# An mLSTM cell between two low-rank FFNs: the state's share of the numerator in three float32r passes instead of one float32 product

**Profile.** How to read it: one execution, slowest core, us unless ns; L and a number is a source line. 1 busy time by engine, 2 the same in 40 slices (tenths; PEclk the granted TensorE clock), 3 DMA queues, 4 the chain that set the end, 5 groups by cost and what they waited for, 6 DMA issues and landing times. The chain is left out here.

```text
span 2035.0 us, 36748 instructions
## 1 busy us (share of the span) xinstructions
PE 1980.6 (97%) x11520; PEld 1681.7 (83%) x11520; DVE 1678.0 (82%) x3301; ACT 1229.3 (60%) x2444; POOL 585.2 (29%) x655
## 2 busy tenths in 40 slices
PE   6999999997999999999999999999997999999998
PEld 4788888886988888888988888888885777777777
DVE  7888888875888888888888888888887888888875
ACT  5878888784544444453544444444543877778776
POOL 3212222201242424242433434242423221222210
PEclk9999999999999999999999999999997999999999
DMA  4544444444555565656464655656563244444431
GB/s 165 119 104 122 115 115 122 103 112 142 160 168 179 151 186 155 183 159 178 151 176 153 172 169 156 185 153 184 157 188 112 83 104 104 116 113 121 103 83 63
DMA packets 339136, 284.00 MB, mean 140 GB/s; under 512 B 246960, under 2 KB 255680, under 8 KB 327184
## 3 DMA queue, kind: packets, MB, share of 16 engines
q1 hardware_dynamic: 333584, 273.55, 47.7%
q10 hardware_dynamic: 5328, 9.52, 1.5%
q0 software_dynamic: 176, 0.34, 0.0%
HBM read 169.83 MB, written 84.15 MB: 125 GB/s over the span
## 5 line engine op out<-in xcount | busy, mean ns | idle before, releaser
L455 DVE TENSOR_TENSOR ffn_h_lo<-ffn_hb,ffn_h_hi 128x512 fp32r<-128x512 f32 x512 | 351.1, 686 | 87.8 <-ACT ffn_h_hi L360 76.1
L356 ACT ACTIVATE ffn_hb<-ffn_hb,w_b 128x512 f32<-128x512 f32 x512 | 336.7, 658 | 70.1 <-PE ffn_hb L496 60.5
L360 ACT ACTIVATE ffn_h_hi<-ffn_hb 128x512 fp32r<-128x512 f32 x512 | 307.0, 600 | 16.2
L897 ACT ACTIVATE cell_wt<-cell_wt,cell_cols 128x128 f32<-128x128 f32 x512 | 159.5, 392 | 27.3 <-DVE cell_wt L1070 27.3
L301 POOL TENSOR_TENSOR ffn_veps<-ffn_mv,ln_eps 128x4 f32<-128x4 f32 x30 | 6.1, 204 | 581.7 <-DVE ffn_mv L385 581.7
L802 POOL TENSOR_TENSOR cell_state_bd<-cell_state,w_head_mask 128x260 f32<-128x260 f32 x126 | 76.8, 631 | 294.3 <-DVE cell_state L1109 261.8
L1264 PE MATMUL cell_wb<-vo_hi,cell_xt_hi 128*128 128x512 f32 x384 | 158.0, 412 | 0.8 <-ACT cell_og L877 0.7
L1266 PE MATMUL cell_wb<-vo_lo,cell_xt_hi 128*128 128x512 f32 x384 | 150.9, 393 | 0.0
L1265 PE MATMUL cell_wb<-vo_hi,cell_xt_lo 128*128 128x512 f32 x384 | 150.0, 391 | 0.0
L1264 PE MATMUL cell_wb<-cell_xt_hi,qk_hi 128*128 128x256 f32 x512 | 143.0, 279 | 0.0
L1266 PE MATMUL cell_wb<-cell_xt_lo,qk_hi 128*128 128x256 f32 x512 | 142.7, 279 | 0.0
(11 more groups left out here) (198 smaller groups left out, 5860.9 us busy)
## 6 DMA issues: line engine op xcount, KB each, us to landing
cell_d_wide<-cell_d_scratch SPq DMA_DIRECT2D x32, 1024.0 KB, 5.3
ffn_moved<-ffn_xn SPq DMA_DIRECT2D x448, 64.0 KB, 2.3
cell_k_stack<-cell_k_scratch SPq DMA_DIRECT2D x96, 256.0 KB, 6.0
cell_q_stack<-cell_q_scratch SPq DMA_DIRECT2D x96, 256.0 KB, 8.2
x_after_ffn<-out_buffer SPq DMA_DIRECT2D x16, 1024.0 KB, 3.8
x_first<-x_after_ffn SPq DMA_DIRECT2D x32, 512.0 KB, 9.2
out_buffer<-x_after_ffn SPq DMA_DIRECT2D x32, 512.0 KB, 4.1
cell_q_scratch<-cell_q_parts SPq DMA_DIRECT2D x32, 512.0 KB, 2.8
```

The lines of the kernel that those rows point to most:

```text
L356: nc.scalar.activation(bank[:, :], bank[:, :], ACT.Gelu_apprx_tanh, bias=b1[:, j:j + 1]).then_inc(gelu_done, 1)
L360: nc.scalar.activation(h_hi[:, j % RING], bank[:, :], ACT.Copy).then_inc(h_hi_done, 1)
L455: nc.vector.tensor_tensor(h_lo[:, j % RING], h_bank[j % RING][:, :], as_f32(h_hi[:, j % RING]), ALU.subtract)\
L897: last = nc.scalar.activation(wt[:, g, j, c], wt[:, g, j, c], ACT.Exp, bias=cols[:, n.parity, c, r:r + 1])
```

**Old kernel.**

| What | Value |
|---|---|
| time, median of 3 executions | 2034.9 us |
| the profiled execution: its own time / its span | 2036.78 us / 2035.0 us |
| busy over the span: TensorE, VectorE, ScalarE, GpSimd | 97%, 82%, 60%, 29% |
| the stretch 600.00 to 930.00 us, inside the cell: TensorE, VectorE, ScalarE, GpSimd busy | 330.00, 284.27, 152.22, 118.49 us; granted TensorE clock 1.00 |
| one step, 950.72 to 983.73 us: the same | 33.01, 28.78, 15.23, 11.86 us |
| float32 state products (line 1378) | 518.8 to 1546.6 us, 256 records: 128 products, each recorded as two |
| in that step: ScalarE ends `og_finish` of the first chunk (line 881) | 955.87 + 0.62 us |
| VectorE waits for the root in `gated` of the first chunk | 0.50 us, until 959.55 |
| VectorE begins `normalise` of the second chunk, after 0.25 us idle | 961.46 us |
| VectorE waits before the last `residual` of a step | 0.70 us, until 974.04 |

**Task.**

```python
x = x + 0.5 * ffn(layernorm(x))          # x: 8 x 1024 x 512, float32
x = x + mlstm(layernorm(x))              # the part that is changed
x = x + 0.5 * ffn(layernorm(x))

def step(carry, inp):                    # mlstm: 8 heads, 32 key and 64 value columns each
    C, n, m = carry
    m_new = maximum(f_t + m, i_t)
    f_act, i_act = exp(f_t + m - m_new), exp(i_t - m_new)
    C = f_act * C + i_act * outer(k_t, v_t)
    n = f_act * n + i_act * k_t
    num = (q_t * qk_scale) @ C
    qn = (q_t * qk_scale) . n
    h_t = num / (maximum(abs(qn), exp(-m_new)) + 1e-6)
    return (C, n, m_new), h_t
# h is normalised over 512, scaled, gated by sigmoid(x @ Wog.T), multiplied by Wout.T
```

**Modification.** The state and the decayed queries are each split into a float32r high part (ScalarE copies) and a low part (a subtraction: GpSimd for the state, VectorE for q). GpSimd spreads both parts of the state block-diagonally. TensorE does three float32r passes per group in place of the float32 product. q is decayed in place in `q_s`; `k_w`, `q_d` lose their double buffers and `log_f` lies in `gate_sum`.

```diff
--- before.py
+++ after.py
@@ -628,14 +628,14 @@
 
         q_stack, k_stack = sb("q_stack", [3 * DK, HG, G, TOK], F32R), sb("k_stack", [3 * DK, HG, G, TOK], F32R)
         q_scratch, k_scratch = (nc.dram_tensor(f"cell_{k}_scratch", [2, HG * DK, G * TOK], F32, kind="Internal").ap() for k in "qk")
-        q_d = sb("q_d", [P, 2, G, TOK])
+        q_d_hi, q_d_lo = sb("q_d_hi", [P, G, TOK], F32R), sb("q_d_lo", [P, G, TOK], F32R)
         k_t = sb("k_t", [P, G, TOK])
-        k_w = sb("k_w", [P, 2, 2, H * DK])
+        k_w = sb("k_w", [P, 2, H * DK])
         v1 = sb("v1", [P, 2, 2, H, DV1])
         og = sb("og", [P, 2, D])
         gate, gate_sum = sb("gate", [H, 2, TOK]), sb("gate_sum", [GATES, TOK])
         m_run = sb("m_run", [H, TOK + 1])
-        log_f, d_sum = sb("log_f", [H, TOK]), sb("d_sum", [H, TOK])
+        log_f, d_sum = gate_sum[0:H, :], sb("d_sum", [H, TOK])
         zeros = sb("zeros", [H, 1])
         rows = sb("rows", [96, TOK])
         cols = sb("cols", [P, 2, 2, ROWS])
@@ -643,7 +643,8 @@
         e_last = sb("e_last", [P, 2, H])
         e_d = sb("e_d", [P, 2, G, TOK])
         state, new_part = sb("state", [P, G, DV1]), sb("new_part", [P, 2, G, DV1])
-        state_bd = sb("state_bd", [P, G, HG, DV1])
+        state_hi, state_lo = sb("state_hi", [P, G, DV1], F32R), sb("state_lo", [P, G, DV1], F32R)
+        bd_hi, bd_lo = sb("bd_hi", [P, G, HG, DV1], F32R), sb("bd_lo", [P, G, HG, DV1], F32R)
         den, rden = sb("den", [P, G, HG]), sb("rden", [P, G, HG])
         h, ho = sb("h", [P, D]), sb("ho", [P, D])
         h_stats, h_mv, h_veps, h_rstd = sb("h_stats", [P, 6]), sb("h_mv", [P, 2]), sb("h_veps", [P, 1]), sb("h_rstd", [P, 1])
@@ -660,8 +661,8 @@
 
         names = """made stats_raw stats_done veps_done rstd_done xn_done turned xt_hi_done xt_lo_done
             gates_done gate_low_done gate_sum_done tanh_done chain keep_m_done rows_turned cols_done e_cols_done d_written d_wide_loaded e_d_loaded e_d_done
-            q_mm q_done q_hi_done q_lo_done k_mm k_done k_hi_done k_lo_done v_mm v_done og_mm og_tanh_done og_done ogw_done kt_mm k_w_done q_d_done
-            e_done wt_done s_done a_done n_done new_done new_copied den_step h_done c_done keep_c_done keep_c_turned bd_done
+            q_mm q_done q_hi_done q_lo_done k_mm k_done k_hi_done k_lo_done v_mm v_done og_mm og_tanh_done og_done ogw_done kt_mm k_w_done q_scaled q_d_hi_done q_d_done state_hi_done state_lo_done
+            e_done wt_done s_done a_done n_done new_done new_copied den_step h_done c_done keep_c_done keep_c_turned bd_hi_done bd_done
             h_stats_raw h_stats_done h_veps_done h_rstd_done h_scaled_done ho_done
             hot_mm hot_hi_done hot_lo_done y_mm y_done res_loaded
             q_written k_written q_stacked k_stacked"""
@@ -669,7 +670,7 @@
         ln_loaded = [sem("ln_loaded0"), sem("ln_loaded1")]
         CHAIN = 12
         D_SUMMED = 8
-        MADE = 8
+        MADE = 9
         OUT_PARTS = range(staging.first_of("out"), staging.behind("out"))
         NEXT_PARTS = range(staging.first_of("ffn2 U1"), staging.behind("ffn2 V2"))
 
@@ -767,7 +768,8 @@
         def _(pool):
             pool.wait_ge(S["xn_done"], 2)
             nc.gpsimd.memset(state[:, :, :], 0.0).then_inc(S["made"], 1)
-            nc.gpsimd.memset(state_bd[:, :, :, :], 0.0).then_inc(S["made"], 1)
+            nc.gpsimd.memset(as_f32(bd_hi[:, :, :, :]), 0.0).then_inc(S["made"], 1)
+            nc.gpsimd.memset(as_f32(bd_lo[:, :, :, :]), 0.0).then_inc(S["made"], 1)
             nc.gpsimd.memset(v1[:, :, :, :, :], 1.0).then_inc(S["made"], 1)
             nc.gpsimd.memset(rows[:, :], 0.0).then_inc(S["made"], 1)
             nc.gpsimd.memset(zeros[:, :], 0.0).then_inc(S["made"], 1)
@@ -797,9 +799,15 @@
                     pool.wait_ge(S["ho_done"], n.count(2, 2))
                 if c == 1 and n.parity == 1:
                     pool.wait_ge(S["keep_c_done"], n.turn() + 1)
+                pool.wait_ge(S["state_hi_done"], n.count(2, c + 1))
+                nc.gpsimd.tensor_tensor(state_lo[:, :, :], state[:, :, :], as_f32(state_hi[:, :, :]), ALU.subtract)\
+                    .then_inc(S["state_lo_done"], 1)
                 for g in range(G):
-                    pool.wait_ge(S["c_done"], n.count(4, 2 * c + g + 1))
-                    nc.gpsimd.tensor_tensor(state_bd[:, g], state[:, g].unsqueeze(1).broadcast_to([P, HG, DV1]),
+                    nc.gpsimd.tensor_tensor(bd_hi[:, g], as_f32(state_hi[:, g]).unsqueeze(1).broadcast_to([P, HG, DV1]),
+                                            head_mask[:, :].unsqueeze(2).broadcast_to([P, HG, DV1]), ALU.mult)\
+                        .then_inc(S["bd_hi_done"], 1)
+                    pool.wait_ge(S["state_lo_done"], n.count(2, c + 1))
+                    nc.gpsimd.tensor_tensor(bd_lo[:, g], as_f32(state_lo[:, g]).unsqueeze(1).broadcast_to([P, HG, DV1]),
                                             head_mask[:, :].unsqueeze(2).broadcast_to([P, HG, DV1]), ALU.mult)\
                         .then_inc(S["bd_done"], 1)
 
@@ -840,23 +848,28 @@
             def gate_low(n):
                 act.wait_ge(S["gates_done"], n.count(1, 1))
                 act.wait_ge(S["tanh_done"], n.count(2))
+                act.wait_ge(S["chain"], n.count(CHAIN))
                 nc.scalar.activation(gate_sum[:, :], gb[LOW_AT:LOW_AT + GATES, 0:TOK], ACT.Copy).then_inc(S["gate_low_done"], 1)
 
             def gate_tanh(n):
                 act.wait_ge(S["gate_sum_done"], n.count(1, 1))
-                act.wait_ge(S["chain"], n.count(CHAIN))
                 for i, r in enumerate((0, 32)):
                     nc.scalar.activation(gate[:, i], gate_sum[r:r + H, :], ACT.Tanh, bias=weights["gate_bias"][r:r + H, :],
                                          scale=1.0 / CAP).then_inc(S["tanh_done"], 1)
 
             def q_evac(n):
                 act.wait_ge(S["q_mm"], n.count(1, 1))
+                act.wait_ge(S["q_d_done"], n.count(1))
                 nc.scalar.activation(q_s[:, :], wb[0][:, :], ACT.Copy, scale=QK_SCALE).then_inc(S["q_done"], 1)
 
             def q_round(n):
                 act.wait_ge(S["q_done"], n.count(1, 1))
                 act.wait_ge(S["q_written"], n.count(16))
                 nc.scalar.activation(q_parts[:, 0], q_s[:, :, :], ACT.Copy).then_inc(S["q_hi_done"], 1)
+
+            def q_d_round(n):
+                act.wait_ge(S["q_scaled"], n.count(1, 1))
+                nc.scalar.activation(q_d_hi[:, :, :], q_s[:, :, :], ACT.Copy).then_inc(S["q_d_hi_done"], 1)
 
             def k_evac(n):
                 act.wait_ge(S["k_mm"], n.count(1, 1))
@@ -901,6 +914,13 @@
                 act.wait_ge(S["new_done"], n.count(1, 1))
                 act.wait_ge(S["c_done"], n.count(4))
                 nc.scalar.activation(new_part[:, :, :, :], new_bank, ACT.Copy).then_inc(S["new_copied"], 1)
+
+            def state_round(n, c):
+                act.wait_ge(S["c_done"], n.count(4, 2 * c + 2))
+                if c == 1 and n.parity == 1:
+                    act.wait_ge(S["keep_c_done"], n.turn() + 1)
+                act.wait_ge(S["bd_done"], n.count(4, 2 * c))
+                nc.scalar.activation(state_hi[:, :, :], state[:, :, :], ACT.Copy).then_inc(S["state_hi_done"], 1)
 
             def hot_evac(n, c):
                 act.wait_ge(S["hot_mm"], n.count(2, c + 1))
@@ -925,6 +945,7 @@
                 og_finish(n, 1)
                 e_d_evac(n)
                 new_evac(n)
+                q_d_round(n)
                 gate_low(n + 1)
                 gate_tanh(n + 1)
                 for i in OUT_PARTS[0:2]:
@@ -932,6 +953,8 @@
 
             def step(n, ahead, ln_ahead):
                 decay_weights(n, 0, 0)
+                if not ahead:
+                    q_d_round(n)
                 if ahead:
                     q_evac(n + 1)
                     q_round(n + 1)
@@ -941,6 +964,7 @@
                 for g in range(G):
                     decay_weights(n, 1, g)
                 if not ahead:
+                    state_round(n, 0)
                     for i in NEXT_PARTS[0:6]:
                         staging.high(act, i)
                 if not n.offset:
@@ -951,11 +975,13 @@
                     og_evac(n + 1, 0)
                     e_cols(n + 1)
                     og_finish(n + 1, 0)
+                    state_round(n, 0)
                     v_evac(n + 1, 1)
                     e_d_evac(n + 1)
                 hot_evac(n, 0)
                 if ahead:
                     new_evac(n + 1)
+                    state_round(n, 1)
                 else:
                     for i in NEXT_PARTS[6:]:
                         staging.high(act, i)
@@ -968,6 +994,8 @@
                 if ln_ahead:
                     gate_low(n + 2)
                     gate_tanh(n + 2)
+                if ln_ahead:
+                    q_d_round(n + 1)
 
             steps(act, front, step)
             at_act_end()
@@ -1055,7 +1083,7 @@
                 dve.wait_ge(S["kt_mm"], n.count(1, 1))
```

(24 more changed lines are left out.)

**Predicted.** TensorE, without idle time in the cell, was taken to bound the kernel. Saving 0.3 us a step but waiting about 0.5 loses 0.2, times 31 about 6 us: 2041 us, range 2024 to 2054 us.

**After the run.** Slower: a run takes 2.4% more time than it did.

The kernel after took 2084.2 us (median of 4 executions, 2078.22 to 2085.86) against 2035.1 us of the kernel before on the same chip: a ratio of 1.0235, 95% interval 1.022 to 1.025. That is 49.1 us more, or 1.6 us for each of the 31 steps that follow another. The profiled execution took 2084.8 us with a span of 2083.0 us.

The account below looks back on a forecast made before the run.

Parts of the forecast that it names:

- The new subtraction fits into the 0.70 us that VectorE idles before the last residual: On VectorE, the subtraction for q's low part was priced at 0.69 us, within 0.70 us of idle time before the last `residual`.
- The root comes late, VectorE waits 1.7 us where it waited 0.50: First chunk: GpSimd's longer spreading delays the root for `h_rstd_of` by 1.2 us; VectorE waits 1.7 us in `gated`, not 0.50.
- TensorE waits about 0.5 us a step for the low parts of x, in front of the gate passes: VectorE's slip uses up 0.5 us of slack before the gate passes; TensorE waits there about 0.5 us a step on average.
- 0.5 us lost a step, 0.3 us saved, 0.2 us net, 6 us in all: Net sum per step in the cell: TensorE's wait against the saving of the passes, times 31, about 6 us slower.
- Three passes come to 0.36 us instead of 0.44, 0.3 us a step: TensorE's state products: three float32r passes of 260 columns save some 0.08 us on each of 128 products, 0.3 us a step.

**Why the prediction was wrong.**

The prediction said 2041 us, 2024 to 2054 us, slower as the likeliest outcome; 2084.2 us was measured, against 2035.1 us before. The side was right, the size too small by a factor of eight (6 us forecast, 49.1 measured).

**The main cause.** The change brought two costs. On GpSimd, the spreading of the state in the first chunk of each 256-token step became five instructions of 3.25 us in place of two of 1.21. It makes the root late on which VectorE waits (1.93 us instead of 0.50), and it makes the block-diagonal state late, on which TensorE's second chunk itself waits. On VectorE, the new subtraction for the low part of q takes 1.78 us, because GpSimd's products of the output gate hold it. VectorE lost all its waits for TensorE (1.8 us a step before), and with its waits for the root it now sets the step: 34.47 us instead of 32.99. With the low spreads of the first chunk and the subtraction both left out, the kernel took 2037.8 us: they account for 46.4 of the 49.1 us. Their costs don't simply add: leaving out only the spreads gave 2047.1 us, only the subtraction 2056.5 us.

**"The new subtraction fits into the 0.70 us that VectorE idles before the last residual": this step failed.** It was priced at 0.69 us like its neighbours. It took 1.78 us at the median and its shortest instance 0.685 us. The rest is a hold: cut to 16 of 512 columns it still took 1.23 us and the kernel 2069.1 us. With GpSimd's two output-gate products cut to 64 columns it took 0.70 us, the mask additions (1024 columns) went from 1.84 to 1.21 us inside the cell, and the kernel from 2084.2 to 2055.2 us. So at the price that was assumed it does fit: VectorE still waited 0.7 us a step there before the last residual. The neighbours that it was priced from read PSUM or ran when GpSimd was idle. The trace before had the sign: in one step the same mask addition took 1.98 us at 971.35 and 1.22 us at 974.65, the first beside GpSimd's products, the second behind them. The change also moved those products: GpSimd's second set of spreads lasts 2.75 us (987.01 to 989.76) where it lasted 1.20 us, so the products start later and also meet the subtraction and the second mask addition. The Trainium skill, page "SBUF — State Buffer", section "Who interferes with whom", states that a VectorE instruction with two SBUF inputs contends with a GpSimd instruction that reads SBUF. The same page of the Trainium skill, section "Summary: rules for kernel authors", says that the second one to issue is fully blocked until the first finishes. By that rule a short instruction is held as long as a long one, and the run with 16 columns agrees (1.23 us).

**"The root comes late, VectorE waits 1.7 us where it waited 0.50": right.** It was 1.93 us. One spread took 1.09 instead of 0.62 us, beside a VectorE instruction with several SBUF inputs, and the subtraction of the state 0.47 instead of the 0.3 us assumed, so the five instructions took 3.25 us instead of 2.7.

**"TensorE waits about 0.5 us a step for the low parts of x, in front of the gate passes": the size came out by luck, the place was wrong.** Without the q subtraction, which leaves the late spreads alone, a step is 0.50 us longer than with both left out. But 0.39 us of that lie at the numerators of the second chunk, whose second group of heads starts 0.05 us after GpSimd's last spread in every step, and 0.13 us at the first output passes. At the gate passes the late root adds nothing; a hold of 0.10 us in every second step is there without it too. That TensorE itself would wait for the longer spreads was given no term.

**"0.5 us lost a step, 0.3 us saved, 0.2 us net, 6 us in all": too small also without the hold.** With GpSimd's products cut to 64 columns, which removes the hold and leaves the late spreads, a step took 33.51 us, 0.5 us more than before, and the kernel 20.4 us more.

**"Three passes come to 0.36 us instead of 0.44, 0.3 us a step": right where it was measured, not for the step.** The numerators of a step took 0.31 us less. But with both costs left out the step was as long as before: output passes took 233.3 instead of 228.5 ns and q and k passes 118.3 instead of 113.3 ns, together about 0.24 us a step, and in every second step, when VectorE also masks the state, TensorE was held for the low parts of h and x. The Trainium skill, page "FP8 and Floating Point Precision", section "TensorE Precision Notes", says that true float32 takes four passes. The trace agrees roughly: 0.44 us for a float32 product of 260 columns is 3.7 times the 0.12 us of one float32r pass. So three passes in place of four touch only a small term, four products of 0.44 us in a step of 33 us.

**The sum missed the coupling.** It asked of each cost whether it fits into an idle stretch, one by one. Alone, the late spreads cost 20 to 22 us and the subtraction 12.5 us over before; together they cost 49. Both draw on the same 1.8 us of waiting: VectorE's waits for TensorE were 0.7 us a step with the late spreads alone, 0.4 us with the subtraction alone, and none with both.

**What to carry to other kernels.**

Before work is put on the second-busiest engine, add up its waits for the busiest one over a whole step (here 1.8 us) and hold the sum of all new costs against it. Then ask of each delayed result who else reads it: the idle time of the second-busiest engine pays nothing where the busiest engine itself waits for a third one (here TensorE for GpSimd's spreads). When an instruction with two SBUF inputs on VectorE is placed, look at what GpSimd runs at that time, and take its price from an instance in the same company; the spread between shortest and median duration of one group shows the holds. A new instruction on an engine with a fixed order also delays the small results that others wait for behind it: here a root of one column. And compare distances between starts block by block, not idle times alone: part of TensorE's holds here was recorded as no idle time.

**What the runs showed of the hardware.**

- A VectorE subtraction of 16 columns with two SBUF inputs took 1.23 us on average beside a GpSimd product, a fill of the same 16 columns 0.072 us. The records don't show the hold as a wait but inside the duration.
- It works both ways: with GpSimd's products cut to 64 columns, its `ogb` product took 0.32 us at 981.82 and 1.50 us at 980.08, the latter beside a mask addition on VectorE.
- The distance between float32r passes differs by 2% and 4% between kernels for the same code and at a granted clock of 1.00: 228.5 or 233.3 ns at 512 columns, 113.3 or 118.3 ns at 256 (each a mean over six distances). A shift of two other tiles by 32 bytes switched the second pair and not the first. No cause was shown.
